# A tied autoencoder on one core: blocks of every 16th column, and two sets of banks for the last logits

## The chip, the cores and the metric

The kernel runs on one core of one Trainium2 chip. The metric is the device time of one execution in microseconds, as the median of several runs. PE is TensorE's matmul side, PEld its weight loads, DVE VectorE, ACT ScalarE, POOL GpSimd, SP SyncE. SP and ACT also issue the DMAs.

## The reference

```
h      = jax.nn.sigmoid(x @ w + b)      # x [1024, 10202] float32, w [10202, 32], b [32]
y_pred = jax.nn.sigmoid(h @ w.T)        # [1024, 10202] float32
```

x and y are 41.8 MB each, w is 1.3 MB; everything is float32.

## The kernel before

x is worked in 8 tiles of 128 rows. A tile has 10202 columns in 5 chunks of 2048 (the last has 2010); a chunk is 16 blocks of 128 columns, in 4 rounds of 4 blocks. For each round PE turns the four blocks by matmuls against an identity (`turn`, L312: the block of x is the loaded weight, the identity streams past it) into one of three PSUM banks, DVE copies the bank to `turned` (L241; L244 and L245 in the last round of a tile), and PE multiplies the turned blocks with w (`add`, L320), four blocks side by side in the four column groups, into `sum_ps`. Once a tile is summed, DVE copies the four partial sums (`copy_quarters`, L251), a matmul adds them (`add_quarters`, L327), and ACT makes h (`hidden`, L195). `decode` (L338) then makes the logits of a chunk in four banks, `logit_ps`, and ACT applies the sigmoid in two instructions of 1024 columns (`probs`, L181) and issues the store of the chunk before (L170).

PSUM has eight banks: three for turning, one for sums, four for logits. A decode therefore waits until both sigmoids of the chunk before have read the four banks, and a sigmoid waits for the decode.

The order is written out by hand for each engine. Decoding runs two chunks late (`LATE = 2`): in the tile step of tile t, PE turns and adds tile t and decodes chunks 3 and 4 of tile t-2 and 0 to 2 of tile t-1. After the loop over tiles, two chunks of tile 6 and all five of tile 7 are left, seven decodes in a row with nothing between them.

x has ten slots of a chunk (two tiles) and so has y. SP loads chunk c of tile t+2 as soon as the same chunk of tile t is turned; a store must have landed before its slot is written again, two tiles later.

w is needed twice. In `add` it stands with 128 rows of w on the partitions; in `decode` with the 32 features on the partitions, four times over. Before, w is loaded into the last two slots of y, `w_raw`, in a layout that spreads 32 partitions per DMA: four DMAs on SP for the first 8192 rows (`w_loads`) and seven small ones on ACT's queue for the rest (`w_end_loads`). DVE then turns it in 32x32 squares twice: `w_rows` (L260, three instructions) for `w_sb`, and `w_columns` (L266, three instructions) for `w_cols`. They stand among the copies of tiles 0 and 1.

The two lines that say how a block is cut and where a logit goes:

```
at = (r % CHUNK_ROUNDS * ROUND + j) * P
ins = nc.tensor.transpose(bank[0:n, j * P:(j + 1) * P], x_sb[:, slot, at:at + n], ident[:, :])
```

Of the kernel before, what the change touches and what calls it, by code (L numbers as in the profile page):

```python
# [5 lines left out]
def rec_autoencoder(nc: bass.Bass, x: bass.AP, w: bass.AP, b: bass.AP, y: bass.AP):  # L6

# [10 lines left out]
    ROWS, V = x.shape  # L18
# [5 lines left out]
    LAST = V - (BLOCKS - 1) * P  # L24
# [9 lines left out]
    PART = D * P  # L34
    PARTS = -(-V // PART)
    PART_BLOCKS = PART // P
# [3 lines left out]
    assert PARTS == 3 and CHUNKS == 5  # L40
# [8 lines left out]
    with ctx:  # L49
# [6 lines left out]
        def sem(name):  # L56
# [4 lines left out]
        w_sb = sb("w_sb", [P, PARTS * PART_BLOCKS, D])  # L61
        w_cols = sb("w_cols", [P, PARTS * PART_BLOCKS, D])
# [20 lines left out]
        w_rows_ready = sem("w_rows_ready")  # L83
# [16 lines left out]
        full = (PARTS - 1) * PART  # L100
        end_blocks = (V - full) // P
        end = full + end_blocks * P
        w_loads = [(w_raw[g * D:(g + 1) * D, 0:PARTS - 1, :, :].rearrange("p m j d -> p m (j d)"),
                    w[0:full, :].rearrange("(m i g j) d -> g i m (j d)", m=PARTS - 1, i=D, g=G)[g])
                   for g in range(G)]
        w_end_loads = [(w_raw[g * D:g * D + end_blocks, PARTS - 1, :, :].rearrange("p j d -> p (j d)"),
                        w[full:end, :].rearrange("(i g j) d -> g i (j d)", i=end_blocks, g=G)[g])
                       for g in range(G)]
        for g in range(G):
            n = min(D, V - end - g * D)  # L110
            if n > 0:
                at = g * D + end_blocks
                w_end_loads.append((w_raw[at:at + 1, PARTS - 1, 0:n, :].rearrange("p j d -> p (j d)"),
                                    w[end + g * D:end + g * D + n, :].rearrange("(o j) d -> o (j d)", o=1)))
# [28 lines left out]
        def _(pool):  # L143
# [7 lines left out]
            nc.gpsimd.memset(w_raw[:, PARTS - 1, :, :], 0.0).then_inc(w_padded, 1)  # L151
# [13 lines left out]
        def _(act):  # L165
# [7 lines left out]
            def probs(t, parity, c, uses):  # L173
# [4 lines left out]
                cols = y_sb[:, slot, :].rearrange("p (k g j) -> p g k j", g=G, j=D)  # L178
                for e in range(EVACS):
                    per = G // EVACS  # L180
                    nc.scalar.activation(  # L181
                        cols[:, e * per:(e + 1) * per, :, :],
                        logit_ps[:, e * per * BANK:(e + 1) * per * BANK].rearrange(
                            "p (g k j) -> p g k j", g=per, j=D),
                        ACT.Sigmoid).then_inc(probs_ready, 1)
# [21 lines left out]
            for g in range(G):  # L207
# [16 lines left out]
            probs(TILES - 2, 1 - last, CHUNKS - LATE, TILES // 2 - 1)  # L224
            hidden(TILES - 1, last)
            for c in range(CHUNKS - LATE + 1, CHUNKS):
                probs(TILES - 2, 1 - last, c, TILES // 2 - 1)
            for c in range(CHUNKS):
                probs(TILES - 1, last, c, TILES // 2 - 1)
# [3 lines left out]
        def _(dve):  # L233
            def copy_round(t, parity, r, reuse):
# [5 lines left out]
                if r < ROUNDS - 1:  # L240
                    nc.vector.tensor_copy(turned[:, slot, :], bank[:, :]).then_inc(round_copied, 1)  # L241
                else:
                    whole = (ROUND - 1) * P
                    nc.vector.tensor_copy(turned[:, slot, 0:whole], bank[:, 0:whole])  # L244
                    nc.vector.tensor_copy(turned[0:LAST, slot, whole:], bank[0:LAST, whole:]).then_inc(round_copied, 1)  # L245

# [6 lines left out]
            def w_rows(m):  # L253

                blocks = slice(m * PART_BLOCKS, (m + 1) * PART_BLOCKS)
                if m == PARTS - 1:
                    dve.wait_ge(w_end_loaded, 16 * len(w_end_loads))
                elif m == 0:
                    dve.wait_ge(w_loaded, 16 * len(w_loads))
                nc.vector.transpose(w_sb[:, blocks, :].rearrange("p i d -> p d i"),  # L260
                                    w_raw[:, m, :, :].rearrange("p j d -> p d j")).then_inc(w_rows_ready, 1)

            def w_columns(m):

                blocks = slice(m * PART_BLOCKS, (m + 1) * PART_BLOCKS)
                nc.vector.transpose(w_cols[:, blocks, :].rearrange("p i j -> p j i"),  # L266
                                    w_raw[:, m, :, :]).then_inc(w_cols_ready, 1)
# [7 lines left out]
            w_rows(0)  # L275
            for r in range(ROUNDS):
                copy_round(0, 0, r, r >= TURNED)
                if r == 2 * CHUNK_ROUNDS - 1:
                    w_rows(1)
                if r == 4 * CHUNK_ROUNDS - 1:  # L280
                    w_rows(2)
            w_columns(0)
            for r in range(ROUNDS):
# [3 lines left out]
                if r == 2 * CHUNK_ROUNDS - 1:  # L287
                    w_columns(1)
                if r == 4 * CHUNK_ROUNDS - 1:
                    w_columns(2)  # L290
# [6 lines left out]
        def _(pe):  # L297
            def turn(t, parity, use, c, started):
# [3 lines left out]
                for r in range(c * CHUNK_ROUNDS, (c + 1) * CHUNK_ROUNDS):  # L302
# [6 lines left out]
                    for j in range(ROUND):  # L309
                        at = (r % CHUNK_ROUNDS * ROUND + j) * P  # L310
                        n = P if (r, j) != (ROUNDS - 1, ROUND - 1) else LAST
                        ins = nc.tensor.transpose(bank[0:n, j * P:(j + 1) * P], x_sb[:, slot, at:at + n], ident[:, :])  # L312
                    ins.then_inc(round_turned, 1)

            def add(t, parity, c):
                for r in range(c * CHUNK_ROUNDS, (c + 1) * CHUNK_ROUNDS):
                    pe.wait_ge(round_copied, ROUNDS * t + r + 1)
                    for j in range(ROUND):
                        n = P if (r, j) != (ROUNDS - 1, ROUND - 1) else LAST
                        ins = nc.tensor.matmul(sum_ps[j * D:(j + 1) * D, 0:P], w_sb[0:n, ROUND * r + j, :],  # L320
                                               turned[0:n, (parity * ROUNDS + r) % TURNED, j * P:(j + 1) * P],
# [8 lines left out]
            def decode(t, parity, c, first):  # L330
                if c == 0:
                    pe.wait_ge(h_ready, t + 1)
                if not first:
                    pe.wait_ge(probs_ready, EVACS * (CHUNKS * t + c))
                for g in range(G):
                    at = slice(g * D, (g + 1) * D)
                    cols = w_cols[at, c * CHUNK_BLOCKS:(c + 1) * CHUNK_BLOCKS, :].rearrange("d k j -> d (k j)")
# [73 lines left out]
```

## Time and profile before

| what | value |
|---|---|
| median of 3 runs | 215.75 us (215.69 to 215.90) |
| the profiled execution's own time | 215.16 us |
| its span, first to last instruction | 213.3 us |
| PE busy | 175.3 us, 82% |
| weight loads | 118.3 us, 55% |
| DVE busy | 113.2 us, 53% |
| ACT busy | 81.9 us, 38% |
| moved by DMA | 85.06 MB, mean 399 GB/s |

The span is 1.86 us shorter than the execution's own time. Matmuls overlap, and the end of each is modelled, so the busy time of PE says that it had work, not that it ran at its peak. The DMA's share is that of its 16 engines.

### The profile page before, as it was taken

Reading aid. Unit: us, or ns where it says so; the run is one execution under the profiler, and the core shown is the slowest. Engines: PE = TensorE matmul, PEld = TensorE weight load, DVE = VectorE, ACT = ScalarE, POOL = GpSimd, SP = SyncE. Lnnn points to the kernel's source line nnn. Section 1 sums busy time; section 2 is a strip of 40 time slices with the busy share of each in tenths; the row PEclk is TensorE's granted clock in tenths of the full one; section 3 lists DMA queues with packets and bytes.
Section 4 is the critical chain, followed back from the end, with each engine's and each line's share of the span. In section 5 each row is a group of like instructions: output and inputs, shape, how many; then the busy total and the mean of one; then the engine's idle time right before and its main releaser. Section 6 shows DMA issues by size and latency. Waiting matters only on the chain.

```text
span 213.3 us, 5610 instructions
## 1 busy us (share of the span) xinstructions
PE 175.3 (82%) x2256; PEld 118.3 (55%) x2256; DVE 113.2 (53%) x182; ACT 81.9 (38%) x90; POOL 3.0 (1%) x12
## 2 busy tenths in 40 slices
PE   0059877899999999999999999999999998356430
PEld 0057666657676776676676677767766764010000
DVE  0339899966764675467556746664665562000000
ACT  0200000035543553454355435444545453743450
POOL 5000000000000000000000000000000000000000
PEclk9999999999999999999999999999999999755555
DMA  6999999999999999999999999999999999999567
GB/s 149 274 365 424 421 419 420 424 414 422 426 425 424 420 424 427 419 425 419 432 422 430 422 425 429 422 433 419 433 422 430 420 415 416 418 416 383 227 287 308
DMA packets 12170, 85.06 MB, mean 399 GB/s; under 512 B 1599, under 2 KB 1599, under 8 KB 3966
## 3 DMA queue, kind: packets, MB, share of 16 engines
q1 hardware_dynamic: 6080, 42.84, 49.7%
q10 hardware_dynamic: 6078, 42.05, 47.5%
q8 instruction: 9, 0.15, 0.3%
q14 instruction: 3, 0.02, 0.0%
HBM read 43.09 MB, written 41.79 MB: 398 GB/s over the span
## 4 chain that ended last, share of the span: by engine, by line
PE 75%; issue 6%; ACT 5%; DMA 5%; DVE 5%; SPq 1%; ACTq 0%; DVEq 0%
PE turn_ps L312 34%; PE logit_ps L338 23%; PE sum_ps L320 17%; ACT y_sb L181 5%; DMA x_sb<-in_r_x_dram 5%; DVE turned L241 4%; SPq L132 1%; DVE w_sb L260 1%; PE sum_ps L327 1%; DVE w_cols L266 0%; ACTq L170 0%; DVE turned L245 0%; DVEq L239 0%; ACTq L177 0%; ACTq L220 0%
## 5 line engine op out<-in xcount | busy, mean ns | idle before, releaser
L241 DVE COPY turned<-turn_ps 128x512 f32<-128x512 f32 x152 | 94.6, 683 | 54.9 <-PE turn_ps L312 54.8
L181 ACT ACTIVATE y_sb<-logit_ps 128x1024 f32<-128x1024 f32 x80 | 77.6, 1022 | 87.4 <-PE logit_ps L338 87.4
L312 PE MATMUL turn_ps<-ident,x_sb 128*128 128x128 f32 (+1 forms) x640 | 86.8, 283 | 16.8 <-DMA x_sb<-in_r_x_dram 13.0
L312 PEld LDWEIGHTS turn_ps<-ident,x_sb 128*128 128x128 f32 (+1 forms) x640 | 70.0, 143 | 46.4 <-issue 35.1
L338 PE MATMUL logit_ps<-w_cols,h_sb 32*128 32x512 f32 x320 | 50.9, 708 | 13.4 <-ACT y_sb L181 13.4
L320 PE MATMUL sum_ps<-turned,w_sb 128*32 128x128 f32 (+1 forms) x1280 | 43.3, 276 | 0.5 <-ACT h_sb L195 0.5
L320 PEld LDWEIGHTS sum_ps<-turned,w_sb 128*32 128x32 f32 (+1 forms) x1280 | 32.5, 109 | 11.5 <-ACT h_sb L195 5.3
L338 PEld LDWEIGHTS logit_ps<-w_cols,h_sb 32*128 32x128 f32 x320 | 13.5, 198 | 27.5 <-ACT y_sb L181 18.0
L195 ACT ACTIVATE h_sb<-sum_ps,bias 128x128 f32<-128x128 f32 x8 | 2.9, 368 | 32.8 <-PE sum_ps L327 32.8
L260 DVE STREAM_TRANSPOSE w_sb<-y_sb 128x1024 f32<-128x1024 f32 x3 | 6.1, 2048 | 9.0 <-DMA y_sb<-in_L_rec_w_dram 9.0
L266 DVE STREAM_TRANSPOSE w_cols<-y_sb 128x1024 f32<-128x1024 f32 x3 | 5.9, 1973 | 0.0
L244 DVE COPY turned<-turn_ps 128x384 f32<-128x384 f32 x8 | 4.4, 550 | 0.0
L213 ACT ACT_TABLE_LOAD x1 | 1.3, 1283 | 5.9 <-issue 5.9
L251 DVE COPY quarters<-sum_ps 128x128 f32<-128x128 f32 x8 | 2.3, 292 | 2.3 <-PE sum_ps L320 2.0
L327 PE MATMUL sum_ps<-quarters,same_d 128*128 128x128 f32 x16 | 3.2, 281 | 0.0
L327 PEld LDWEIGHTS sum_ps<-quarters,same_d 128*128 128x128 f32 x16 | 2.4, 191 | 0.8 <-issue 0.8
L245 DVE COPY turned<-turn_ps 90x128 f32<-90x128 f32 x8 | 2.2, 278 | 0.0
L158 POOL TENSOR_SCALAR_AFFINE_SELECT same_d<-same_d 128x128 f32<-128x128 f32 x4 | 1.2, 308 | 0.6
L151 POOL MEMSET y_sb<- 128x1024 f32 x1 | 1.0, 951 | 0.3 <-POOLq L400 0.3
L153 POOL TENSOR_SCALAR_AFFINE_SELECT ident<-ident 128x128 f32<-128x128 f32 x1 | 0.3, 292 | 0.2 <-POOL ident L152 0.2
L213 ACT ACTIVATE warm<-ident 1x1 f32<-1x1 f32 x1 | 0.2, 202 | 0.0
L155 POOL MEMSET same_d<- 128x128 f32 x1 | 0.2, 204 | 0.1
(5 smaller groups left out, 0.6 us busy)
## 6 DMA issues: line engine op xcount, KB each, us to landing
x_sb<-in_r_x_dram SPq DMA_DIRECT2D x32, 1024.0 KB, 21.8
out_dram<-y_sb ACTq DMA_DIRECT2D x32, 1024.0 KB, 17.4
x_sb<-in_r_x_dram SPq DMA_DIRECT2D x8, 1005.0 KB, 24.1
out_dram<-y_sb ACTq DMA_DIRECT2D x8, 1005.0 KB, 17.2
y_sb<-in_L_rec_w_dram SPq DMA_DIRECT2D x4, 256.0 KB, 5.0
y_sb<-in_L_rec_w_dram ACTq DMA_DIRECT2D x4, 60.0 KB
bias<-in_L_rec_b_dram ACTq DMA_DIRECT2D x4, 0.1 KB, 4.7
y_sb<-in_L_rec_w_dram ACTq DMA_DIRECT2D x2, 4.0 KB
```

The source lines that it names most:

```text
L181: nc.scalar.activation(cols[:, e * per:(e + 1) * per, :, :], logit_ps[:, e * per * BANK:(e + 1) * per * BANK].rearrange("p (g k j) -> p g ...
L195: nc.scalar.activation(h_sb[:, parity, :], sum_ps[:, P:2 * P], ACT.Sigmoid, bias=bias[:, 0:1]).then_inc(h_ready, 1)
L241: nc.vector.tensor_copy(turned[:, slot, :], bank[:, :]).then_inc(round_copied, 1)
L244: nc.vector.tensor_copy(turned[:, slot, 0:whole], bank[:, 0:whole])
L245: nc.vector.tensor_copy(turned[0:LAST, slot, whole:], bank[0:LAST, whole:]).then_inc(round_copied, 1)
L251: nc.vector.tensor_copy(quarters[:, :], sum_ps[:, 0:P]).then_inc(quarters_copied, 1)
L260: nc.vector.transpose(w_sb[:, blocks, :].rearrange("p i d -> p d i"), w_raw[:, m, :, :].rearrange("p j d -> p d j")).then_inc(w_rows_ready, 1)
L266: nc.vector.transpose(w_cols[:, blocks, :].rearrange("p i j -> p j i"), w_raw[:, m, :, :]).then_inc(w_cols_ready, 1)
L312: ins = nc.tensor.transpose(bank[0:n, j * P:(j + 1) * P], x_sb[:, slot, at:at + n], ident[:, :])
L320: ins = nc.tensor.matmul(sum_ps[j * D:(j + 1) * D, 0:P], w_sb[0:n, ROUND * r + j, :], turned[0:n, (parity * ROUNDS + r) % TURNED, j * P:(j ...
L327: nc.tensor.matmul(sum_ps[:, P:2 * P], same_d[:, :], quarters[:, :], start=True, stop=True).then_inc(sum_ready, 1)
L338: ins = nc.tensor.matmul(logit_ps[:, g * BANK:(g + 1) * BANK], h_sb[at, parity, :], cols, start=True, stop=True)
```

## The change

A block is no longer 128 neighbouring columns of a chunk but every 16th column: block m of a chunk holds columns m, m+16, m+32 and so on. A row of w that belongs to partition p in chunk c, block m, is then row 2048c + 16p + m: the 16 rows of a partition lie together in memory (2 KB), and w can be loaded straight into the form that `add` uses, over 128 partitions. `w_raw` and `w_rows` are gone. `w_columns` turns from `w_sb` and writes its result with a step of 16 elements, so that `w_cols` and with it the logits are in the order of the columns of y; the sigmoid then writes 1024 neighbouring elements instead of runs of 32.

The padding is full width: two small memsets on POOL clear columns 2010 to 2047 of x's last slots, and the 90-column last block and its two DVE copies become one of the usual size.

The four banks of turning and sums are now one tensor, `work_ps`. After the loop they are used as a second set for logits: chunk 4 of tile 6 and chunks 1 and 3 of tile 7 go there. `decode(..., behind=1)` waits for the sigmoids of the chunk two back.

```
-        w_raw = y_sb[:, 2 * CHUNKS - 2:, :].rearrange("p a b -> p (a b)")[:, 0:PARTS * D * D].rearrange(
-            "p (m j d) -> p m j d", j=D, d=D)
-
-        turn_ps = [pb(f"turn_ps{i}", [P, BANK]) for i in range(TURN_BANKS)]
-        sum_ps = pb("sum_ps", [P, BANK])
+        work_ps = pb("work_ps", [P, (TURN_BANKS + 1) * BANK])
+        turn_ps = [work_ps[:, i * BANK:(i + 1) * BANK] for i in range(TURN_BANKS)]
+        sum_ps = work_ps[:, TURN_BANKS * BANK:]
...
+        w_loads = [(w_sb[:, 0:CHUNKS - 1, :, :].rearrange("p c m d -> p c (m d)"),
+                    w[0:last, :].rearrange("(c p m) d -> p c (m d)", p=P, m=rows_each))]
+        w_end_loads = [
+            (w_sb[0:spread, CHUNKS - 1, :, :].rearrange("p m d -> p (m d)"),
+             w[last:last + spread * rows_each, :].rearrange("(p m) d -> p (m d)", m=rows_each)),
...
+            for parity in range(2):
+                step(nc.gpsimd.memset(x_sb[:, parity * CHUNKS + CHUNKS - 1, V - last:], 0.0))
...
-            for g in range(G):
-                act.dma_start(bias[g * D:(g + 1) * D, 0:1], b.rearrange("(d o) -> d o", o=1)).then_inc(bias_loaded, 16)
             act.wait_ge(w_padded, 1)
             for to, rows in w_end_loads:
                 act.dma_start(to, rows).then_inc(w_end_loaded, 16)
+            for g in range(G):
+                act.dma_start(bias[g * D:(g + 1) * D, 0:1], b.rearrange("(d o) -> d o", o=1)).then_inc(bias_loaded, 16)
...
+                    nc.scalar.activation(y_sb[:, slot, at], logits[:, at], ACT.Sigmoid).then_inc(probs_ready, 1)
...
+            def w_columns(first, stop):
+
+                nc.vector.transpose(w_cols[:, first:stop, :].rearrange("k c (i m) -> k c m i", m=CHUNK_BLOCKS),
+                                    w_sb[:, first:stop, :, :]).then_inc(w_cols_ready, stop - first)
...
-                        ins = nc.tensor.transpose(bank[0:n, j * P:(j + 1) * P], x_sb[:, slot, at:at + n], ident[:, :])
+                        m = r % CHUNK_ROUNDS * ROUND + j
+                        ins = nc.tensor.transpose(bank[:, j * P:(j + 1) * P], x_sb[:, slot, m::CHUNK_BLOCKS],
+                                                  ident[:, :])
...
-            decode(TILES - 2, 1 - last, CHUNKS - LATE, False)
+            decode(TILES - 2, 1 - last, CHUNKS - 2, False)
             add_quarters(TILES - 1)
-            decode(TILES - 2, 1 - last, CHUNKS - LATE + 1, False)
+
+            pe.wait_ge(round_copied, ROUNDS * TILES)
+            pe.wait_ge(h_ready, TILES)
+            decode(TILES - 2, 1 - last, CHUNKS - 1, True, work_ps)
             for c in range(CHUNKS):
-                decode(TILES - 1, last, c, False)
+                decode(TILES - 1, last, c, False, work_ps if c % 2 else logit_ps, 1)
```

DVE's row at the start of the program, before. `turn_ps` are the banks of turned blocks, `y_sb` holds `w_raw`:

```order
L260 STREAM_TRANSPOSE w_sb<-y_sb 128x32x32 [waits w_loaded]
L241 COPY turned<-turn_ps 128x512 [waits round_turned] x8
L260 STREAM_TRANSPOSE w_sb<-y_sb 128x32x32
L241 COPY turned<-turn_ps 128x512 [waits round_summed,round_turned] x8
L260 STREAM_TRANSPOSE w_sb<-y_sb 128x32x32 [waits w_end_loaded]
L241 COPY turned<-turn_ps 128x512 [waits round_summed,round_turned] x3
L244 COPY turned<-turn_ps 128x384 [waits round_summed,round_turned]
L245 COPY turned<-turn_ps 90x128
L266 STREAM_TRANSPOSE w_cols<-y_sb 128x32x32
```

The same place after; `work_ps` holds the turned blocks:

```order
L230 COPY turned<-work_ps 128x512 [waits round_turned] x8
L230 COPY turned<-work_ps 128x512 [waits round_summed,round_turned] x4
L240 STREAM_TRANSPOSE w_cols<-w_sb 128x2x16x32 [waits w_loaded]
L230 COPY turned<-work_ps 128x512 [waits round_summed,round_turned] x12
L236 COPY quarters<-work_ps 128x128 [waits round_summed]
L240 STREAM_TRANSPOSE w_cols<-w_sb 128x2x16x32
```

The three turnings for `w_sb` are gone from DVE's row, and the first one for `w_cols` stands in tile 0.

PE's row behind the loop over tiles, before, from the first decode that is left. `logit_ps` are the four banks of logits, `sum_ps` the bank of sums:

```order
L338 MATMUL logit_ps<-w_cols,h_sb 128x512 [waits probs_ready]
L338 MATMUL logit_ps<-w_cols,h_sb 128x512 x3
L327 MATMUL sum_ps<-quarters,same_d 128x128 [waits quarters_copied]
L338 MATMUL logit_ps<-w_cols,h_sb 128x512 [waits probs_ready]
L338 MATMUL logit_ps<-w_cols,h_sb 128x512 x3
L338 MATMUL logit_ps<-w_cols,h_sb 128x512 [waits probs_ready,h_ready]
```

And after:

```order
L309 MATMUL logit_ps<-w_cols,h_sb 128x512 [waits probs_ready]
L309 MATMUL logit_ps<-w_cols,h_sb 128x512 x3
L298 MATMUL work_ps<-quarters,same_d 128x128 [waits quarters_copied]
L309 MATMUL work_ps<-w_cols,h_sb 128x512 [waits h_ready,round_copied]
L309 MATMUL work_ps<-w_cols,h_sb 128x512 x3
L309 MATMUL logit_ps<-w_cols,h_sb 128x512 [waits probs_ready,h_ready]
L309 MATMUL logit_ps<-w_cols,h_sb 128x512 x3
L309 MATMUL work_ps<-w_cols,h_sb 128x512 [waits probs_ready]
```

The decodes now alternate between the two sets of four banks, and the second of them waits for h of the last tile instead of for a sigmoid.

## Rows read from the trace of the kernel before

**Rows 1.** The page, share of each engine and of the DMA in 40 equal slices of the span.
```profile
PE   0059877899999999999999999999999998356430
...
PEclk9999999999999999999999999999999999755555
DMA  6999999999999999999999999999999999999567
GB/s 149 274 365 424 421 419 420 424 414 422 426 425 424 420 424 427 419 425 419 432 422 430 422 425 429 422 433 419 433 422 430 420 415 416 418 416 383 227 287 308
```

**Rows 2.** Chain of waits, start us, us, what: the first load and two tile steps.
```profile
2.60 10.30 DMA x_sb<-in_r_x_dram
...
79.55 0.22 PE sum_ps L327 x2
...
81.85 2.03 PE turn_ps L312 x16
...
100.49 0.22 PE sum_ps L327 x2
```

**Rows 3.** Chain of waits: the last tile, from its start to one whole turn.
```profile
178.02 0.04 ACT y_sb L181
...
195.52 2.13 PE logit_ps L338 x8
...
197.73 0.36 ACT y_sb L181
...
199.72 2.13 PE logit_ps L338 x8
```

**Rows 4.** Stretches: us, busy of PE, PEld, DVE, ACT, POOL, then PEclk, DMA share, GB/s.
```profile
0.00:5.00 5.00, 0.00 (x0) 0.00 (x0) 0.00 (x0) 0.00 (x0) 3.02 (x12) 1.00 0.63 144
5.00:10.00 5.00, 0.00 (x0) 0.00 (x0) 1.05 (x1) 1.49 (x2) 0.00 (x0) 1.00 0.99 268
10.00:15.00 5.00, 1.96 (x10) 1.99 (x11) 1.65 (x2) 0.00 (x0) 0.00 (x0) 1.00 1.02 344
...
50.00:100.00 50.00, 49.99 (x676) 34.30 (x675) 30.58 (x55) 23.72 (x27) 0.00 (x0) 1.00 1.01 424
...
190.00:195.00 5.00, 2.09 (x8) 0.52 (x8) 0.00 (x0) 2.73 (x4) 0.00 (x0) 0.50 0.95 388
195.00:200.00 5.00, 2.37 (x12) 0.79 (x16) 0.00 (x0) 2.40 (x3) 0.00 (x0) 0.50 0.81 332
200.00:205.00 5.00, 2.88 (x16) 0.75 (x16) 0.00 (x0) 1.94 (x2) 0.00 (x0) 0.50 0.67 275
205.00:210.00 5.00, 1.02 (x8) 0.00 (x0) 0.00 (x0) 1.94 (x2) 0.00 (x0) 0.50 0.71 294
210.00:214.00 4.00, 0.00 (x0) 0.00 (x0) 0.00 (x0) 0.00 (x0) 0.00 (x0) 0.50 0.47 195
```

**Rows 5.** Stretches again: one microsecond while only w is loaded.
```profile
3.00:4.00 1.00, 0.00 (x0) 0.00 (x0) 0.00 (x0) 0.00 (x0) 0.69 (x3) 1.00 0.95 242
```

**Rows 6.** Groups by shape: line engine op, shapes xcount | busy us, mean ns | idle.
```profile
L312 PEld LDWEIGHTS turn_ps<-ident,x_sb 128*128 128x128 f32 x632 | 69.3, 143 | 46.4 <-issue 35.1 <-DVE turned L241 8.0
...
L260 DVE STREAM_TRANSPOSE w_sb<-y_sb 128x1024 f32<-128x1024 f32 x3 | 6.1, 2048 | 9.0 <-DMA y_sb<-in_L_rec_w_dram 9.0
L266 DVE STREAM_TRANSPOSE w_cols<-y_sb 128x1024 f32<-128x1024 f32 x3 | 5.9, 1973 | 0.0
...
L312 PEld LDWEIGHTS turn_ps<-ident,x_sb 128*90 128x90 f32 x8 | 1.0, 124 | 0.0
```

**Rows 7.** Timeline: start us, us, engine line op, tiles, shapes xcount.
```profile
22.35 0.66 PE L312 MATMUL turn_ps<-ident,x_sb 128*128 128x128 f32 x4 [1.18 <-DVE turned L241]
...
26.98 1.53 PE L312 MATMUL turn_ps<-ident,x_sb 128*128 128x128 f32 x12
27.04 2.10 DVE L260 STREAM_TRANSPOSE w_sb<-y_sb 128x1024 f32<-128x1024 f32 x1
...
208.12 0.34 ACTq L170 DMA_DIRECT2D out_dram<-y_sb  x1
```

More of the change, by code:

```diff
@@ L23, in rec_autoencoder @@
     BLOCKS = -(-V // P)
-    LAST = V - (BLOCKS - 1) * P
     ROUND = 4
@@ L39, in rec_autoencoder @@
     assert D == 32 and BLOCKS % (ROUND * CHUNK_ROUNDS) == 0 and TILES % 2 == 0 and TILES >= 4
-    assert PARTS == 3 and CHUNKS == 5
+    assert CHUNKS == 5
     x_tiles = x.rearrange("(t p) v -> t p v", p=P)
@@ L60, in rec_autoencoder @@
         y_sb = sb("y_sb", [P, 2 * CHUNKS, CHUNK])
-        w_sb = sb("w_sb", [P, PARTS * PART_BLOCKS, D])
-        w_cols = sb("w_cols", [P, PARTS * PART_BLOCKS, D])
+        w_sb = sb("w_sb", [P, CHUNKS, CHUNK_BLOCKS, D])
+        w_cols = sb("w_cols", [P, CHUNKS, BANK])
         turned = sb("turned", [P, TURNED, ROUND * P])
@@ L98, in rec_autoencoder @@
         stored = [sem(f"stored{i}") for i in range(2 * CHUNKS)]
[L100 to L108, printed above, removed]
-        for g in range(G):
[L110 to L114, printed above, removed]
+        last = (CHUNKS - 1) * CHUNK
+        rows_each = CHUNK_BLOCKS
+        whole = (V - last) // rows_each
+        spread = whole // 16 * 16
+        left = V - last - whole * rows_each
+        w_loads = [(w_sb[:, 0:CHUNKS - 1, :, :].rearrange("p c m d -> p c (m d)"),
[3 more added lines that the diff above has]
+             w[last:last + spread * rows_each, :].rearrange("(p m) d -> p (m d)", m=rows_each)),
+            (w_sb[spread:whole, CHUNKS - 1, :, :].rearrange("p m d -> p (m d)"),
+             w[last + spread * rows_each:V - left, :].rearrange("(p m) d -> p (m d)", m=rows_each)),
+            (w_sb[whole:whole + 1, CHUNKS - 1, 0:left, :].rearrange("p m d -> p (m d)"),
+             w[V - left:V, :].rearrange("(p m) d -> p (m d)", m=left)),
+        ]
         block = ctx.enter_context(nc.Block())
@@ L177, in probs @@
                 act.wait_ge(logits_ready, CHUNKS * t + c + 1)
-                cols = y_sb[:, slot, :].rearrange("p (k g j) -> p g k j", g=G, j=D)
+                half = CHUNK // EVACS
                 for e in range(EVACS):
[L180 to L185, printed above, removed]
+                    at = slice(e * half, (e + 1) * half)
+                    nc.scalar.activation(y_sb[:, slot, at], logits[:, at], ACT.Sigmoid).then_inc(probs_ready, 1)
                     if e == 0 and (uses is not None or c or parity):
@@ L223, in _ @@
             last = (TILES - 1) % 2
-            probs(TILES - 2, 1 - last, CHUNKS - LATE, TILES // 2 - 1)
             hidden(TILES - 1, last)
-            for c in range(CHUNKS - LATE + 1, CHUNKS):
-                probs(TILES - 2, 1 - last, c, TILES // 2 - 1)
+            probs(TILES - 2, 1 - last, CHUNKS - 2, TILES // 2 - 1)
+            probs(TILES - 2, 1 - last, CHUNKS - 1, TILES // 2 - 1, work_ps)
             for c in range(CHUNKS):
-                probs(TILES - 1, last, c, TILES // 2 - 1)
+                probs(TILES - 1, last, c, TILES // 2 - 1, work_ps if c % 2 else logit_ps)
             store(TILES - 1, last, CHUNKS - 1)
@@ L239, in copy_round @@
                     dve.wait_ge(round_summed, ROUNDS * t + r + 1 - TURNED)
[L240 to L245, printed above, removed]
+                nc.vector.tensor_copy(turned[:, slot, :], bank[:, :]).then_inc(round_copied, 1)
             def copy_quarters(t, first):
@@ L318, in add @@
                     for j in range(ROUND):
[L319 to L321 removed]
+                        ins = nc.tensor.matmul(sum_ps[j * D:(j + 1) * D, 0:P],
+                                               w_sb[:, c, r % CHUNK_ROUNDS * ROUND + j, :],
+                                               turned[:, (parity * ROUNDS + r) % TURNED, j * P:(j + 1) * P],
                                                start=(r == 0), stop=(r == ROUNDS - 1))
@@ L328, in add_quarters, with decode @@
                                  start=True, stop=True).then_inc(sum_ready, 1)
-            def decode(t, parity, c, first):
+            def decode(t, parity, c, first, logits=logit_ps, behind=0):
                 if c == 0:
@@ L333, in decode @@
                 if not first:
-                    pe.wait_ge(probs_ready, EVACS * (CHUNKS * t + c))
+                    pe.wait_ge(probs_ready, EVACS * (CHUNKS * t + c - behind))
                 for g in range(G):
                     at = slice(g * D, (g + 1) * D)
-                    cols = w_cols[at, c * CHUNK_BLOCKS:(c + 1) * CHUNK_BLOCKS, :].rearrange("d k j -> d (k j)")
-                    ins = nc.tensor.matmul(logit_ps[:, g * BANK:(g + 1) * BANK], h_sb[at, parity, :], cols,
+                    ins = nc.tensor.matmul(logits[:, g * BANK:(g + 1) * BANK], h_sb[at, parity, :], w_cols[at, c, :],
                                            start=True, stop=True)
```

50 lines of the change are left out of this document (13 added, 37 removed).

## The prediction

> **What bounds the kernel now.** I read the 40 slices first [rows 1]. Two resources look full at once. PE shows 9 from the seventh slice to the thirty-first, and the DMA shows 9 from the second slice to the thirty-seventh at about 420 GB/s. Only the end is different: PE and DMA both have gaps there, and the granted clock of PE has fallen to its lower level, 1.2 GHz.
>
> The chain of waits then tells which of the two sets the pace up to the tail. From one adding of quarters to the next a tile step takes 100.49 - 79.55 = 20.94 us, all of it PE's work; x is in the chain only once, at the first load [rows 2]. So PE makes a tile in 20.94 us. The DMA moves 85.06 / 8 = 10.6 MB for a tile, which at the 424 GB/s of 50 to 100 us [rows 4] takes 25.1 us. PE is ahead of the DMA, and the difference stands in queues: loads are asked for two tiles early, stores land late. Nobody waits for that yet, since ten slots of x and of y lie between.
>
> The tail starts at 178.0 us. There PE and ACT take turns: a decode of 2.13 us, then two sigmoids, then the next decode, 199.72 - 195.52 = 4.20 us for a chunk [rows 3]. ACT makes 1 MB in 4.20 us, 250 GB/s, and the queue of stores runs dry: 388, 332, 275, 294 GB/s, then 195 [rows 4]. The last store is issued at 208.12 us [rows 7], and the span ends at 213.3.
>
> **The tail.** The change takes the turns away, but the bytes stay. After 190 us the DMA moved 5 x (388 + 332 + 275 + 294) + 4 x 195 GB/s = 7.2 MB [rows 4]. At 424 GB/s that is 17.0 us, to 207.0. From the issue of the last store, 208.46, to the end of the span are 4.84 us, of which its 1.03 MB need 2.4; of the other 2.4 us I keep 1.0 behind the last byte, since the way in front is covered by other stores. That gives 208.0 us, a gain of 5.3. It comes in full only if ACT is early enough. With both sets of banks a chunk costs the longer of a decode (2.13 at the low clock) and the two sigmoids (4.20 - 2.13 = 2.07 with hand-over): seven chunks in 7 x 2.1 = 14.7 us, plus 1.5 for the last sum, the quarters and h. That is about 16 us from the start of the tail, where before it was 31. The wait in `decode` for h and the last copy stands in front of six decodes, but ACT has chunk 3 of tile 6 to work on meanwhile.
>
> **The start.** By 15 us the DMA has moved 5 x (144 + 268 + 344) GB/s = 3.78 MB [rows 4]. At 424 from 2.6 us, when x is first asked for [rows 2], it would be 5.26 MB. So 1.48 MB are lost, or 3.5 us. While only w is on the way the rate is 242 GB/s at a share of 0.95 [rows 5]: the DMAs that write 32 partitions each keep the engines occupied and move little, and x, over 128 partitions, reaches 424. The new w goes over 128 partitions, but in packets of 2 KB, not 4 KB. No row shows such a packet. The one bound is that all of the loss goes, -3.5 us. For the other, a packet of 4 KB took 4096 x 16 x 0.95 / 242 = 257 ns; if that is a price per packet, 512 packets on 16 engines cost 8.2 us and not 4.1, so +4.1 us. I take -2.0, the share of w alone: 1 MB at 242 takes 4.3 us, at 424 2.5, and a little for the small end loads. Span 206.0.
>
> In the Trainium skill, "SBUF — State Buffer", section "Door 1: The DMA port swizzle", 32 partitions from a multiple of 32 reach 8 of 16 ports; half of the 424 is near the 242 of the row. By that rule the whole of w's part is won; by the price per packet none.
>
> **DVE's row.** Gone are three turnings for `w_sb`. The first lies before x lands; the other two stand between copies that PE waits for, 2 x 2.05 us [rows 6, 7]. The turnings for `w_cols` become 1024 + 1024 + 512 columns in place of three of 1024, 5 us for 5.9 [rows 6]. One full copy in place of two pieces saves a start-up per tile. With x some 2 us earlier PE reaches the loop about 4.1 + 0.9 + 2 = 7 us earlier. That is worth nothing by itself, because the DMA is full anyway, but it moves the start of the tail to 171, and ACT's last sigmoid to 171 + 16 = 187. The last store must be out by 206.0 - 4.8 = 201.2. So PE has a **slack of 14 us**: it may lose that much over the whole program at no price. The two memsets on POOL and the order of ACT's first DMAs lie before x arrives. Sigmoids that write whole rows in place of runs of 32 I cost at nothing: a faster ACT would be hidden by the DMA, a slower one by the slack.
>
> **The weight loads of turning.** This is the cost that the change adds and the trace doesn't show. Each of the 640 blocks is now loaded with a step of 64 bytes. A load of 128 columns lasts 143 ns, one of 90 lasts 124 [rows 6], so a column takes 0.5 ns and reading all takes about 64; the rest is latency. Matmuls of turning follow each other at (1.53 - 0.66) / 8 = 0.109 us [rows 7]. The next load runs under the matmul before, so it has 109 - 64 = 45 ns to spare. Below: DVE's turning with a stepped input is 2048 ns against 1973 with a contiguous one [rows 6], 4% more, or 3 ns on 64. Above: those instructions take 2.0 ns for each stepped element, which would be 256 ns for 128. A doubling gives 128 ns, 19 over the matmul, 12 us in 640 loads, within the slack. The point is at 109 + 14/640 us = **131 ns**: up to there the time doesn't change. I take 64 to 128, since the nearest pair of rows with and without a step differs by 4% only, and because the reading is hidden below 109.
>
> The Trainium skill, "SBUF — State Buffer", same section, says that SBUF has lines of 16 bytes and that an access that goes to a new line each time pays a penalty; with a step of 64 bytes every element does. It would turn the forecast into the first rival if the penalty is over a doubling. The pair of DVE rows speaks against a large one, but both write with a step, which can hide it.
>
> **The sum.** 213.3 - 5.3 - 2.0 = 206.0 us of span; the execution's own time is 1.86 more, 207.9. The median of the runs was 0.6 over the profiled execution, so the forecast for the median is **208.5 us**, 3.4% faster.
>
> **Rivals.**
>
> *Weight loads become the bound (slower).* If a stepped load holds PE for 200 ns, turning costs 640 x 91 = 58 us more, 14 of them free: 208.5 + 44 = 252 us. At the 256 ns of DVE's elements it is 94 - 14 = 80 more, 288 us. It decides from 142 ns on: (142 - 109) x 640 = 21 us, less 14, is the 7 us that were won. For it: each element is in a place of its own, and 2.0 ns for a stepped element stands in the trace. Against it: the 4%. Chance 0.24, a third of that below 164 ns, which is (164 - 109) x 640 = 35 less 14, 21 more, 230 us.
>
> *The start gives nothing.* Packets of 2 KB cost as much as those of 4 KB, and the start term is between 0 and +4.1: 210.5 to 214.6, which I put at 211. For it: the DMA was slow from 10 to 15 us too, when w had mostly landed [rows 4]. Chance 0.20.
>
> *The change doesn't do what it says.* The tail keeps its turns, since the waits for landed stores or for h hold ACT. Then only the start is left: seven steps of 4.20 from 171 end at about 204, and it ends at 210 to 215. Chance 0.03.
>
> *The floor is not there.* If stores alone can go faster than 424 GB/s, ACT's end at 187 counts, and it may be under 205. Every full slice says 414 to 433 [rows 1], so 0.03.
>
> **How the numbers follow.** The forecast, 206 to 210.5, has 0.50. With the second rival 0.70, the part of the first up to 230 us 0.08, the third 0.03: a range from 205 to 230 holds about 0.81. The likeliest side's own range is 205 to 213. A measurement of this kernel can tell about 0.2%, 0.43 us, from no change. Faster by more: the forecast 0.50, the second rival 0.20 and the fourth 0.03, 0.73. Within: 0.03, the first rival close to its point (0.02) and the third (0.01). Slower: 0.24, the rest of these two.
>
> **What would show it.** The period of the turning matmuls in one unbroken run of twelve: 1.53 us as now, up to 1.8 if a load needs 128 ns, over 2.5 at 200. A tile step of 21 to 22 us. The tail: sigmoids back to back, 2.0 to 2.2 us a chunk, the last of them at 185 to 195 us, and the DMA at 9 in all slices but the last one or two, with more than 400 GB/s. Stretches from 0 to 10 us at over 300 GB/s mean that the start term is right. If PE's chain shows turning at half or more of the span, with DMA shares below 9, the first rival has come true.

## The result and the profile after

| | before | after |
|---|---|---|
| median | 215.72 us (215.50 to 215.90, 4 runs) | 213.16 us (212.55 to 213.52, 4 runs) |
| ratio, 95% interval | | 0.9875 [0.9858, 0.9893] |
| profiled execution, its span | 215.16, 213.3 us | 213.52, 211.7 us |

The change makes the kernel 1.2% faster. Forecast were 208.5 us and 3.4%: the sign was right, the size off by almost a factor of three.

The page of the kernel after, in the same 40 slices as [rows 1], with ACT added:

```profile
PE   0099896999999999999999999999999998762000
...
ACT  1100000333734363535353535443554355698000
...
PEclk9999999999999999999999999999999999999555
DMA  6999999999999999999999999999999999999960
GB/s 194 365 406 425 419 424 421 420 415 426 426 422 422 426 426 421 423 421 424 430 423 423 431 424 423 428 428 422 427 431 423 422 422 416 417 413 419 419 280 23
```

The part of the forecast that looked hardest came true. ACT works without a gap in the tail (9 and 8), and the DMA shows 9 to the 38th slice, with 413 to 431 GB/s from the fourth on. What was not foreseen are the last two slices: 280 GB/s, then 23, for 10 us in which PE, DVE and ACT have nothing left to do.

The stretches that answer to [rows 4], with the same columns:

```profile
0.00:5.00 5.00, 0.00 (x0) 0.00 (x0) 0.00 (x0) 0.42 (x1) 2.87 (x14) 1.00 0.57 182
5.00:10.00 5.00, 0.00 (x0) 0.00 (x0) 0.00 (x0) 1.07 (x2) 0.00 (x0) 1.00 1.04 361
10.00:15.00 5.00, 4.54 (x25) 4.57 (x26) 2.93 (x5) 0.00 (x0) 0.00 (x0) 1.00 0.99 402
...
200.00:205.00 5.00, 0.00 (x0) 0.00 (x0) 0.00 (x0) 0.00 (x0) 0.00 (x0) 0.50 0.90 370
205.00:210.00 5.00, 0.00 (x0) 0.00 (x0) 0.00 (x0) 0.00 (x0) 0.00 (x0) 0.50 0.11 44
```

By 15 us 5 x (182 + 361 + 402) = 4.73 MB have moved, against 3.78 MB: 0.95 MB more, worth 2.2 us at 424 GB/s. In the microsecond of [rows 5] the rate is 348 GB/s where it was 242:

```profile
3.00:4.00 1.00, 0.00 (x0) 0.00 (x0) 0.00 (x0) 0.00 (x0) 0.64 (x3) 1.00 1.03 348
```

After 200 us nothing computes; five microseconds run at 370 GB/s and the next five at 44.

The same after 203 us, a microsecond a row:

```profile
203.00:204.00 1.00, 0.00 (x0) 0.00 (x0) 0.00 (x0) 0.00 (x0) 0.00 (x0) 0.50 0.82 339
204.00:205.00 1.00, 0.00 (x0) 0.00 (x0) 0.00 (x0) 0.00 (x0) 0.00 (x0) 0.50 0.61 250
205.00:206.00 1.00, 0.00 (x0) 0.00 (x0) 0.00 (x0) 0.00 (x0) 0.00 (x0) 0.50 0.22 89
206.00:207.00 1.00, 0.00 (x0) 0.00 (x0) 0.00 (x0) 0.00 (x0) 0.00 (x0) 0.50 0.12 49
207.00:208.00 1.00, 0.00 (x0) 0.00 (x0) 0.00 (x0) 0.00 (x0) 0.00 (x0) 0.50 0.06 25
208.00:209.00 1.00, 0.00 (x0) 0.00 (x0) 0.00 (x0) 0.00 (x0) 0.00 (x0) 0.50 0.08 32
209.00:210.00 1.00, 0.00 (x0) 0.00 (x0) 0.00 (x0) 0.00 (x0) 0.00 (x0) 0.50 0.06 24
210.00:211.00 1.00, 0.00 (x0) 0.00 (x0) 0.00 (x0) 0.00 (x0) 0.00 (x0) 0.50 0.04 16
```

Here is the place where the time stayed. A share of 0.06 is one of sixteen DMA engines, and 24 or 25 GB/s is what one engine moves. Fifteen engines are done by about 207 us, most of them by 206, and one alone goes on to 210.8. If the 0.82 MB after 203 us had been spread over all sixteen, they would have taken 1.9 us, to 204.9; with the 1.0 us of the forecast behind that, the span would be 205.9. The forecast was 206.0, the measured span is 211.7.

The chain of waits, for the tile step that answers to [rows 2]:

```profile
77.13 1.07 PE logit_ps L309 x8
...
79.21 2.15 PE work_ps L282 x16
...
98.66 1.07 PE logit_ps L309 x8
```

From the decode behind the adding of quarters to the next such decode are 98.66 - 77.13 = 21.53 us, where before it was 20.94. Turning a chunk takes 2.15 where it took 2.03. The weight loads of turning, answering to [rows 6]:

```profile
L282 PEld LDWEIGHTS work_ps<-ident,x_sb 128*128 128x128 f32 x640 | 79.8, 196 | 38.6 <-issue 32.5 <-DVE turned L230 4.4
```

A weight load lasts 196 ns, 53 more than before. If all of that is reading, the 128 columns, put at 64 ns before, take about 117, an estimate.

The tail on the timeline: the first sigmoid of the tail, the last two, and the last store.

```profile
178.07 1.02 ACT L176 ACTIVATE y_sb<-logit_ps 128x1024 f32<-128x1024 f32 x1 [2.28 <-PE logit_ps L309]
...
192.78 1.16 ACT L176 ACTIVATE y_sb<-logit_ps 128x1024 f32<-128x1024 f32 x1
...
193.68 1.17 ACT L176 ACTIVATE y_sb<-logit_ps 128x1024 f32<-128x1024 f32 x1
194.88 0.34 ACTq L165 DMA_DIRECT2D out_dram<-y_sb  x1
```

Sigmoids follow each other at 0.90 us, 1.8 a chunk. The tail starts at 178.07 as before, not at 171, since the slower tile steps gave back what the start had won. The last store is issued at 194.88, 13 us earlier than before, and ahead of the 201.2 that the DMA needed.

### The profile page after: what moved, and what is told of

The parts are those of the page before. It is cut to its first block, busy times and chain, and to the rows that moved or that the text cites. A ratio compares the mean times of both kernels' runs of the same rounds, so it can differ in the third digit from the quotient of the medians.

```text
span 211.7 us, 5595 instructions
## 1 busy us (share of the span) xinstructions
PE 174.4 (82%) x2256; PEld 126.7 (60%) x2256; DVE 106.1 (50%) x171; ACT 81.3 (38%) x90; POOL 2.9 (1%) x14
## 4 chain that ended last, share of the span: by engine, by line
PE 76%; ACT 5%; issue 4%; DMA 4%; DVE 2%; ACTq 0%; SPq 0%; DVEq 0%
PE work_ps L282 40%; PE work_ps L290 18%; PE logit_ps L309 17%; ACT y_sb L176 5%; DMA x_sb<-in_r_x_dram 4%; DVE turned L230 1%; PE work_ps L298 1%; DVE w_cols L240 1%; ACTq L165 0%; SPq L125 0%; ACT h_sb L186 0%; DVEq L229 0%; ACTq L211 0%; DVE quarters L236 0%; ACTq L185 0%
## 5 line engine op out<-in xcount | busy, mean ns | idle before, releaser
L230 DVE COPY turned<-work_ps 128x512 f32<-128x512 f32 x160 | 99.4, 682 | 70.5 <-PE work_ps L282 70.5
L282 PEld LDWEIGHTS work_ps<-ident,x_sb 128*128 128x128 f32 x640 | 79.8, 196 | 38.6 <-issue 32.5
L282 PE MATMUL work_ps<-ident,x_sb 128*128 128x128 f32 x640 | 91.2, 292 | 12.5 <-DMA x_sb<-in_r_x_dram 10.5
L176 ACT ACTIVATE y_sb<-logit_ps 128x1024 f32<-128x1024 f32 x74 | 72.1, 1029 | 75.9 <-PE logit_ps L309 75.9
L309 PE MATMUL logit_ps<-w_cols,h_sb 32*128 32x512 f32 x296 | 42.2, 639 | 3.1 <-ACT y_sb L176 3.1
L290 PE MATMUL work_ps<-turned,w_sb 128*32 128x128 f32 x1280 | 43.2, 276 | 0.5 <-ACT h_sb L186 0.5
L290 PEld LDWEIGHTS work_ps<-turned,w_sb 128*32 128x32 f32 x1280 | 32.5, 109 | 9.9 <-ACT h_sb L186 5.3
L176 ACT ACTIVATE y_sb<-work_ps 128x1024 f32<-128x1024 f32 x6 | 6.0, 1089 | 0.0
L309 PE MATMUL work_ps<-w_cols,h_sb 32*128 32x512 f32 x24 | 3.4, 638 | 1.8 <-ACT y_sb L176 1.3
L240 DVE STREAM_TRANSPOSE w_cols<-w_sb 128x1024 f32<-128x1024 f32 (+1 forms) x3 | 4.9, 1624 | 0.0
```

The costliest lines, as they stand in the source:

```text
L176: nc.scalar.activation(y_sb[:, slot, at], logits[:, at], ACT.Sigmoid).then_inc(probs_ready, 1)
L240: nc.vector.transpose(w_cols[:, first:stop, :].rearrange("k c (i m) -> k c m i", m=CHUNK_BLOCKS), w_sb[:, first:stop, :, :]).then_inc(w_co ...
L282: ins = nc.tensor.transpose(bank[:, j * P:(j + 1) * P], x_sb[:, slot, m::CHUNK_BLOCKS], ident[:, :])
L309: ins = nc.tensor.matmul(logits[:, g * BANK:(g + 1) * BANK], h_sb[at, parity, :], w_cols[at, c, :], start=True, stop=True)
```

## The experiments

The theory: the end is set by one DMA engine that falls behind the other fifteen over the whole run. In the kernel before, the other fifteen pause in the gaps of the tail and it catches up; with gapless stores it can't. Rivals: the mean rate sets the end (the theory of record), the code that the engines fetch is what makes one engine late, or the addresses in memory are.

A store counts its semaphore up once per engine, so the trace's records of these counts tell how far the last engine is behind. For some stores of the kernel after, worked out from those records:

```
store lands at, us                       89.3  140.5  180.8  193.7  206.3
last engine behind the eighth, us        1.75   3.77   5.29   5.77   5.92
```

The lag grows by about 0.2 us a store through the loop over tiles, by 0.1 in the tail, and hardly at all once the computing is over, by 194 us. For the kernel before it is 1.52, 3.27 and 4.21 us at 87.8, 138.7 and 179.8 us; in its tail it falls to 0.44 at the last store. One of its gaps, and the microsecond behind it:

```profile
206.00:207.00 1.00, 0.02 (x3) 0.00 (x0) 0.00 (x0) 0.85 (x1) 0.00 (x0) 0.50 0.06 25
207.00:208.00 1.00, 0.00 (x0) 0.00 (x0) 0.00 (x0) 1.00 (x2) 0.00 (x0) 0.50 1.07 451
```

In the gap one engine goes on alone. The counts of the last eight stores of the kernel before show that it never pauses:

```
eighth engine, us  190.62  193.15  195.61  198.10  201.54  205.74  209.97  212.43
last engine, us    195.17  197.67  200.20  202.78  205.29  207.86  210.40  212.87
```

The last counts stay 2.5 to 2.6 us apart to the end, which is the pace of full traffic; only the others wait 4.2 us from store to store. So two limits stood within 0.5 us of each other in the kernel before: the turns of PE and ACT, and the late engine. That the last count is the same engine's each time is read from its even steps; the probes below were run on the changed kernel only.

**The tail alone.** The kernel before, with only the second set of banks:

```
+            pe.wait_ge(round_copied, ROUNDS * TILES)
+            pe.wait_ge(h_ready, TILES)
+            decode(TILES - 2, 1 - last, CHUNKS - 1, True, work_ps)
             for c in range(CHUNKS):
-                decode(TILES - 1, last, c, False)
+                decode(TILES - 1, last, c, False, work_ps if c % 2 else logit_ps, 1)
```

> The kernel before with only the second set of banks for the last seven decodes; w and the blocks as before. Theory of record (bytes over 424 GB/s set the end): the stores run full to 207 us and the span is 208.0, time 209.9. Theory of the late engine (after the change the other fifteen DMA engines are done by 204 to 206 us, and one alone works at 25 GB/s, a share of 0.06, from 207 to 210.8): the same engine is late here too, the start loses 2 us more than after the change, so most engines end at 206 to 207 and the span is 213 to 214, time 215 to 216, no gain at all.

Measured: 215.70 us against 215.58, ratio 0.9999 [0.9989, 1.0009], span 213.6. Its page:

```profile
ACT  0200000045544543554354445354536444994000
...
DMA  6999999999999999999999999999999999999980
GB/s 151 275 354 428 419 417 427 422 408 428 423 423 426 418 430 419 430 416 426 425 426 428 423 426 425 427 423 429 423 428 427 418 417 421 419 414 418 419 330 24
```

The turns of decode and sigmoid are gone and the DMA is full to the 38th slice, and the time is the same. The gain of 5.3 us that the mean rate promised isn't there. Full DMA slices at the end were bought with an end at which one engine works alone:

```profile
208.00:210.00 2.00, 0.00 (x0) 0.00 (x0) 0.00 (x0) 0.00 (x0) 0.00 (x0) 0.50 0.10 41
210.00:212.00 2.00, 0.00 (x0) 0.00 (x0) 0.00 (x0) 0.00 (x0) 0.00 (x0) 0.50 0.06 24
```

The last engine's last count comes at 213.1 us, against 212.9 in the kernel before: the late engine was as busy there, so the tail had nothing to give.

**The blocks and the loading of w alone.** The kernel after with its tail in the old order:

```
-            decode(TILES - 2, 1 - last, CHUNKS - 1, True, work_ps)
+            decode(TILES - 2, 1 - last, CHUNKS - 1, False)
             for c in range(CHUNKS):
-                decode(TILES - 1, last, c, False, work_ps if c % 2 else logit_ps, 1)
+                decode(TILES - 1, last, c, False)
```

> The kernel after with the tail in its old order, one set of banks. If the end is set by turns of decode and sigmoid, the tail starts at 178 as in both kernels and the last store is issued at 208: span 213.3, no change against before, since what DVE's row and the earlier x gain is given back by tile steps of 21.53 us in place of 20.94. If the start's 2.2 us mattered here, it would be 211.

Measured: 215.83 us, ratio 0.9986 [0.9956, 1.0016]. Its ten runs lie in two groups, four at 213.8 to 214.2 and six at 215.8 to 216.3, and the profile is of the first (span 212.2). The granted clock, as a mean over the span, is 0.932 to 0.935 in the first group and 0.924 to 0.928 in the second; whether that is the cause is not settled. The median says no change, as expected, but four runs are 1.5 us or more faster than that.

```profile
DMA  5999999999999999999999999999999999997568
GB/s 193 386 388 424 423 424 420 417 418 426 426 421 428 421 425 423 420 425 424 429 425 422 430 426 423 430 423 426 428 426 428 421 418 414 417 395 315 215 259 333
```

The start has the new rates, and the end has the old gaps. Here the last engine has caught up, 0.10 us behind the eighth at the last store, and its last counts are once 3.8 us apart: it had to wait, and the turns of PE and ACT set the end. So neither part alone gives a clear gain, as each moves one of two limits that lie side by side. With the tail's new order in both kernels, the blocks and w's loading are worth 215.70 - 213.16 = 2.5 us, close to the 2.2 us of bytes that move earlier.

**More code to fetch.** The kernel after, with PE's loop over tiles written out:

```
-            with pe.Fori(0, (TILES - 2) // 2) as i:
+            for i in range((TILES - 2) // 2):
```

> The kernel after with PE's loop over tiles written out: the same work, but four tiles' worth of PE's program more to fetch. Theory code (the late engine is late because the program's packets, nine of 16 KB at 1.07 us each, all go through it): about nine packets more, 8 to 10 us more on the one engine, the others done at 204 to 206 as before; span 219 to 221. Theory slow engine (that engine is slower for itself): the packets are spread or fall elsewhere, span within 1 us of 211.7.

Measured: 213.01 us in two runs, span 211.1. The page's row of the queue that fetches code, then stretches of 2 us:

```profile
q8 instruction: 18, 0.29, 0.5%
```

```profile
204.00:206.00 2.00, 0.00 (x0) 0.00 (x0) 0.00 (x0) 0.00 (x0) 0.00 (x0) 0.50 0.61 251
206.00:208.00 2.00, 0.00 (x0) 0.00 (x0) 0.00 (x0) 0.00 (x0) 0.00 (x0) 0.50 0.32 133
208.00:210.00 2.00, 0.00 (x0) 0.00 (x0) 0.00 (x0) 0.00 (x0) 0.00 (x0) 0.50 0.06 24
```

Eighteen packets of 16 KB in place of nine, and the end didn't move. The work went to engines with time to spare: more of them are busy at 206 to 208, and one is still last. Nine packets of about 1.07 us on the late engine would have moved its end by over 9 us, and its last count came at 210.6 us, against 211.3 in the kernel after. That the first nine are not the cause either shows in the kernel after itself: its trace has no packet of code between 100.2 and 187.4 us, and in that time the lag grew from 2.2 to 5.5 us. This rival has fallen.

**120 and 8 rows.** The five last stores cut in two:

```
+                parts = [slice(0, 120), slice(120, P)] if isinstance(t, int) and t == TILES - 1 else [slice(0, P)]
+                for rows in parts:
+                    act.dma_start(y_tiles[t, rows, cols],
+                                  y_sb[rows, slot, 0:cols.stop - cols.start]).then_inc(stored[slot], 16)
```

> The kernel after with each of the five stores of the last tile issued as two, 120 rows and 8 rows. If 120 rows go over 15 engines and the one left out is the late one, it has 40 packets of 0.31 us less, 12 us, and all engines end at 204 to 206: span 206, time 208. If another engine is left out, the late one has as much as before or one packet more per store: span 211.7 to 213.5. Either way the others get at most 5 packets more, 1.6 us.

Measured: 219.23 us, ratio 1.0143 [1.0091, 1.0195]; neither of the two expected ends.

```profile
202.00:204.00 2.00, 0.00 (x0) 0.00 (x0) 0.00 (x0) 0.74 (x1) 0.00 (x0) 0.50 0.90 266
...
212.00:214.00 2.00, 0.00 (x0) 0.00 (x0) 0.00 (x0) 0.00 (x0) 0.00 (x0) 0.50 0.06 25
```

At a share of 0.90 the sixteen engines moved only 266 GB/s. The DMAs of 120 rows keep them occupied and move little, as w's loads over 32 partitions did [rows 5]. This edit changes two things at once and says nothing on the late engine, except that one engine is still alone at 212 to 214.

**Which engine is late.** Fourteen tiny DMAs behind the last store, on the same queue, over 15, 14 and so on down to 4, then 2 and 1 rows:

```
+            for k, n in enumerate(probe_rows):
+                act.dma_start(x_sb[0:n, 0, 16 * k:16 * (k + 1)],
+                              x_tiles[0, 0:n, 16 * k:16 * (k + 1)]).then_inc(probed[k], 16)
```

> The kernel after, and behind the last store fourteen DMAs of 64 bytes per row, over 15, 14, 13 and so on down to 1 row, on the same queue. A DMA over k rows uses k engines. If the engines are taken from the first on and the late one is the last of 16, all fourteen land with the fifteen that are in time, at 204 to 207, and only the store itself at 211. If it is engine k, the probes over more than k rows land at 211 and the others at 204 to 207. The span is 211 to 213 in either case.

From the records of their semaphores, the time of the last count in us:

```
rows       15      10       8       6       5       4       2       1
last   212.06  213.00  213.38  213.75  213.93  208.42  207.27  207.33
```

All probes over five rows or more wait for the late engine, those over four or fewer don't. So it is the fifth, if a DMA over k rows takes the first k engines; "the fifth" below means the engine that a DMA over five rows uses and one over four does not. With its probes the kernel took 216.79 us in a single run, span 214.6, longer than the 211 to 213 expected.

**Work for four, work for five.** If that is so, packets added to the first four engines cost nothing, and the same number over five engines shifts the end by its whole length.

```
+            for k in range(8):
+                act.dma_start(x_sb[4 * k:4 * (k + 1), 0, :],
+                              x_tiles[0, 4 * k:4 * (k + 1), 0:CHUNK]).then_inc(added, 16)
```

The second has 5 where this has 4.

> The kernel after, and behind the last store eight loads of 4 rows of 8 KB into a slot of x that is no longer read. They go to the first four engines, eight packets of 0.31 us each, 2.5 us. The probes put the late engine at number five and the first four done at 204.5 to 206.4. Theory of the one late engine: the four are done by 209, before the fifth; span 211.5 to 212, as after the change. Theory of the bytes (all engines share what there is): 0.26 MB more, 0.6 us; span 212.3.

> The same with eight loads of 5 rows, so that the fifth engine gets eight packets too. Theory of the one late engine: its work ends 2.5 us later; span 214.0 to 214.5. Theory of the bytes: 0.33 MB more, 0.8 us; span 212.5. If the late engine isn't the fifth, no change against the eight loads of 4 rows.

Measured: 213.35 us with four (ratio 0.9890 [0.9867, 0.9913]) and 215.82 with five (1.0001 [0.9988, 1.0013]). Stretches of the one with four, then of the one with five:

```profile
208.00:209.00 1.00, 0.00 (x0) 0.00 (x0) 0.00 (x0) 0.00 (x0) 0.00 (x0) 0.50 0.06 24
...
210.00:211.00 1.00, 0.00 (x0) 0.00 (x0) 0.00 (x0) 0.00 (x0) 0.00 (x0) 0.50 0.04 16
```

```profile
208.00:209.00 1.00, 0.00 (x0) 0.00 (x0) 0.00 (x0) 0.00 (x0) 0.00 (x0) 0.50 0.06 24
...
211.00:212.00 1.00, 0.00 (x0) 0.00 (x0) 0.00 (x0) 0.00 (x0) 0.00 (x0) 0.50 0.06 25
212.00:213.00 1.00, 0.00 (x0) 0.00 (x0) 0.00 (x0) 0.00 (x0) 0.00 (x0) 0.50 0.04 16
```

Eight packets on the fifth engine cost 215.82 - 213.35 = 2.47 us, 0.31 each, and eight on each of the first four cost next to nothing: 213.35 in two runs, beside 213.13 for the changed kernel on the same chip. The records of the one with five show it directly: its last eight counts stand at 210.9 to 213.1 us, 0.31 apart, one engine working off eight packets alone. This is the experiment on which the account rests: the end is the end of the fifth engine, not of the bytes.

**Relief.** Part of the last store taken off twelve engines and given to the first four; `relief` stores the columns from 1206 on of 4 rows, 16a + b4 and those 4, 8 and 12 behind it, and SP issues the other half of them:

```
+            act.dma_start(y_tiles[TILES - 1, :, c0:c0 + MAIN], y_sb[:, 2 * CHUNKS - 1, 0:MAIN]).then_inc(stored[2 * CHUNKS - 1], 16)
+            for a in range(4):
+                for b4 in range(4):
+                    relief(act, a, b4)
```

> The kernel after with the last store cut: 1206 of its 2010 columns as one DMA over 128 rows, the other 804 in 32 DMAs of 4 rows, half from ACT, half from SP, which only the first four engines carry. The fifth has 40% of eight packets less, 1.0 us, the first four 3.0 us more, to 209.4 at the latest. Theory of the one late engine: span 1.0 us less than after the change, 210.7. Theory of the bytes: no gain, or a loss for the 32 issues, 211.7 to 213.

> The changed kernel unaltered, beside the others on the same chip: 213.2 us, ratio 0.9875.

Measured side by side: 213.94 us (0.9920 [0.9900, 0.9940]) for the relief and 213.13 (0.9883 [0.9865, 0.9901]) for the changed kernel. No gain; the relief is 0.4% slower.

```profile
208.00:209.00 1.00, 0.00 (x0) 0.00 (x0) 0.00 (x0) 0.00 (x0) 0.00 (x0) 0.50 0.16 61
209.00:210.00 1.00, 0.00 (x0) 0.00 (x0) 0.00 (x0) 0.00 (x0) 0.00 (x0) 0.50 0.16 63
```

From 208 to 210 between two and three engines work (0.16). By the records of the counts the first four are through at 210.7 and not at 209.4, and the fifth at 210.5, no earlier than the 210.5 of the changed kernel beside it. That comparison hides a gain: in this execution the fifth finished the sixth store from the end at 198.7 us, in the other at 198.0. From there to the end of its part of the last store it needed 11.8 us instead of 12.6, 0.7 of the 1.0 expected. The first four took 1.3 us longer than planned, so the relief made a second late group; why they did is not shown. Whether a better way of dealing rows to engines would gain is open.

**Other addresses.** Rows of x and y dealt to the tiles the other way:

```
-    x_tiles = x.rearrange("(t p) v -> t p v", p=P)
-    y_tiles = y.rearrange("(t p) v -> t p v", p=P)
+    x_tiles = x.rearrange("(p t) v -> t p v", p=P)
+    y_tiles = y.rearrange("(p t) v -> t p v", p=P)
```

> The kernel after with rows of x and y dealt to tiles the other way: partition p of tile t holds row 8p + t, not row 128t + p. Every engine still moves the same partitions and bytes, from and to other addresses in memory. Theory engine: the fifth is late whatever the addresses, by 4 to 6 us on the others; span 211 to 212, ratio 0.987. Theory addresses: the lateness comes from where the fifth engine's rows lie in memory; another engine is late, or none, and the span is 206 to 210, or the rate leaves 424 GB/s altogether.

Measured: 213.37 us, ratio 0.9886 [0.9864, 0.9908], span 212.0.

```profile
209.00:210.00 1.00, 0.00 (x0) 0.00 (x0) 0.00 (x0) 0.00 (x0) 0.00 (x0) 0.50 0.06 24
210.00:211.00 1.00, 0.00 (x0) 0.00 (x0) 0.00 (x0) 0.00 (x0) 0.00 (x0) 0.50 0.06 24
```

One engine alone from 208 to 211 us, as before. The lateness doesn't follow these addresses; that it is the fifth here too was not probed.

**The step of the loads.** Steps of 1, 2, 4, 8 and 16 elements inside a block, at lines 284, 286, 288, 290 and 292. Four chunks of five turn other columns than the kernel needs, so this run doesn't compute the function and only its times count:

```
+                        if c == 0:
+                            ins = nc.tensor.transpose(out, x_sb[:, slot, m:m + P], ident[:, :])
+                        elif c == 1:
+                            ins = nc.tensor.transpose(out, x_sb[:, slot, m:m + 2 * P:2], ident[:, :])
```

> The kernel after with the step inside a block 1, 2, 4, 8 and 16 elements in chunks 0 to 4, at a line each; chunks 0 to 3 turn other columns than the kernel needs, so only the times count. Theory 16-byte places: steps of 1 and 2 load in 141 ns as before, steps of 4, 8 and 16 in 196. Theory any step: step 1 at 141, all others at 196. Theory distance: it grows with the step, 141, 148, 155, 175, 196. In none does the pace of the matmuls leave 109 to 112 ns.

Measured: 212.98 us in a single run. Weight loads by line from 54 to 178 us, then the chain's rows of turning one chunk:

```profile
L288 PEld LDWEIGHTS work_ps<-ident,x_sb 128*128 128x128 f32 x96 | 12.5, 210 | 1.3 <-issue 1.2
L286 PEld LDWEIGHTS work_ps<-ident,x_sb 128*128 128x128 f32 x95 | 12.2, 207 | 4.5 <-issue 3.8
L292 PEld LDWEIGHTS work_ps<-ident,x_sb 128*128 128x128 f32 x96 | 11.7, 195 | 5.0 <-issue 4.6
L290 PEld LDWEIGHTS work_ps<-ident,x_sb 128*128 128x128 f32 x96 | 11.6, 193 | 5.1 <-issue 4.6
...
L284 PEld LDWEIGHTS work_ps<-ident,x_sb 128*128 128x128 f32 x80 | 8.6, 141 | 5.0 <-issue 3.8 <-DVE turned L230 1.2
```

```profile
79.89 2.21 PE work_ps L288 x16
...
92.62 2.12 PE work_ps L284 x16
...
96.82 2.29 PE work_ps L286 x16
```

141 ns without a step, 193 to 210 with any. A step of 2, which leaves two elements in 16 bytes, costs as much as one of 16. That is the theory of any step. The expectation on the pace missed: with steps of 2 and 4 a chunk takes 2.29 and 2.21 us, where the one without a step takes 2.12. Why these two pay more than steps of 8 and 16 (2.14 and 2.15 us) is not shown; their loads are the longest, 207 to 210 ns.

## Why the forecast was right in direction and wrong in size

**What bounds the kernel** held in the main: the DMA was the resource that counts, though one engine of it and not the mean, and PE's tile step, longer by 0.59 us, cost nothing. One reading was off without harm: PE's slices of 9 run from the ninth to the thirty-third [rows 1].

**The tail** is the step that failed: "of the other 2.4 us I keep 1.0 behind the last byte". The bytes were right, and so was the rate: by the mean, all would have been over at 204.9 us. The step took sixteen engines as one. They don't end together. The fifth is 5.9 us behind the eighth when the last stores land, and the term that stood at 1.0 us measured 211.7 - 204.9 = 6.8. This turned a gain of 5.3 into none, as the tail alone shows: the late engine already ran without a pause to the end of the kernel before. In the trace before, the lag was there to be read: stores landed over 4 us apart on different engines at 180 us. I read only shares and GB/s averaged over all sixteen.

**The start**, -2.0, was right in size: 2.2 us by bytes, 2.5 by the pair of runs with the same tail. It is the whole gain. Its sign, over 300 GB/s from 0 to 10 us, didn't come: 182 and 361 are 272 in the mean. That the gain reaches the end because the late engine's work starts earlier as well is argued; its last count came at 211.3 us, 1.8 before that of the tail alone.

**DVE's row** was forecast to bring PE 7 us ahead and the tail to 171. PE was 3.2 us ahead in the first tile of the loop (its adding of quarters at 55.37 us against 58.60) and 2.6 in the second (77.13 - 0.22 against 79.55 [rows 2]), and the tail started at 178.07. Most of the miss is the price of DVE's turnings: they were put at 2 x 2.05 us, but PE waited 1.18 and 1.23 us behind them, as the first of these waits showed [rows 7]. Up to 60 us its waits for DVE's copies sum to 3.8 us before and 2.1 after, and x came 2.6 us earlier; the slower loads took some of that back, in the loop 0.59 us a tile. It was harmless, as the last store was out 6 us before the time that the sum gave it.

**The weight loads** were put between 64 and 128 ns of reading, against a point of 131. They nearly doubled, to about 117, inside that range; turning went from 109 ns a block to 112 to 114. The first load of each run, which nothing covers, pays the rest. The first rival needed 142 and didn't come.

**The rivals.** That the start gives nothing was put at 210.5 to 214.6 us, and the measured median of 213.16 lies in it by luck: its reason is refuted by 4.73 MB at 15 us. The same holds for the third, 210 to 215, as the turns are gone. None of the rivals named engines that end apart. The Trainium skill has a sentence that would have pointed there: "DMA: Bandwidth & Descriptors", section "Latency and other measured facts", says that two engines, 7 and 15, are usually slower in traces. Here one is slower too, by the probes the fifth; no run ties that count to those numbers.

**Still open:** why the fifth engine falls behind. More code and other addresses don't change it, and the lag all but stops growing when the computing ends. What else that engine carries was not found.

## What to carry to other kernels

When a tail is made gapless, the end is no longer mean bytes over mean rate but the end of the slowest DMA engine. Look at how far apart the sixteen counts of one store land, and at the last slices for a share of 1/16. Price a saving in the tail against that engine: if its counts keep an even step through gaps that look wasteful, it has no gap of its own, and closing them gains nothing. A load of weights under a matmul has slack that can pay for a stepped read; work out how much before fearing or ignoring the step.

## What was not expected of the hardware

- One DMA engine of sixteen, the fifth by the probes of the changed kernel, was 5.9 us behind the eighth after 200 us of full traffic, and 5.25 at the end of the kernel with the tail alone.
- Stores over 120 rows ran at 266 GB/s with the engines 90% busy, where 128 rows give 424.
- Any step in a turning weight load made it longer by 52 to 69 ns: 141 ns without, 207 with a step of 2 elements, 195 with 16. In the Trainium skill, "SBUF — State Buffer", section "Door 1: The DMA port swizzle", two hits in a line of 16 bytes are enough for full speed; with a step of 2 there are two, and the load was not at full speed, so here the measurement decides.
